# Attention over 16 batches: who copies a chunk's own keys, and where the steps of the triangular inverses stand

## What was changed

- The copy of a chunk's own keys into KS (`own_keys_of`) goes from GpSimd (`tensor_copy`) to ScalarE (`activation`, Copy), as the first thing of its slot.
- VectorE's steps of the inverses move: the first sum of `lane_eights` from the head of chunk 0's slot to chunk 7's, between the masks (`triangles`) and the second maximum; the solve steps from chunks 6 and 7 to chunks 5 and 6; the long sum of `lane_left` from chunk 2 to chunk 1.
- The 2048-element sums of `lane_left` and `lane_right` are each done as two of 1024 elements, the second of them behind the slot's second maximum; l_left and l_done now rise three times a batch.
- GpSimd's loop is written by batches: the same products, `normalise` behind the products of `lane_left`, `values_of` last, and no copies of keys between them.

```diff
@@ signals @@
-        l_left, l_done = sig("l_left", 4), sig("l_done", 4)
+        l_left, l_done = sig("l_left", 6), sig("l_done", 6)
@@ sync @@
-                    after(sp, it, l_done, 2 * (n + 1) + 1)
+                    after(sp, it, l_done, 3 * (n + 1) + 2)
@@ gpsimd @@
-            def own_keys_of(it, e):
-                n, c, a, q = chunk(e)
-                if c == 0:
-                    after(pool, it, f_in, n)
-                if c == 1:
-                    after(pool, it, score[1], e - 2)
-                else:
-                    after(pool, it, keys[1], 7 * ((e - 2) // NCH) + (e - 2) % NCH)
-                gate(pool, pool_passed)
-                pool.tensor_copy(KS[:, e % 2, :, CH * c:CH * (c + 1)], Fs[:, n % 2, :, a, 1, CH * q:CH * (q + 1)]).then_inc(own_keys.sem, 1)
-
...
-                for j in range(SL):
-                    n, c, _, _ = chunk(j)
-                    own_keys_of(it, j + 1)
-                    if c == 2:
-                        normalise(it, 2 * n - 1)
-                    elif c == 6:
-                        normalise(it, 2 * n)
-                    if c < 3:
-                        lanes(it, n + 1, c + 2)
-                    elif c == 6:
-                        lanes(it, n + 2, 0)
-                    elif c == 7:
-                        values_of(it, n + 1)
-                        lanes(it, n + 2, 1)
+                for n in range(NP2):
+                    lanes(it, n + 1, 2)
+                    lanes(it, n + 1, 3)
+                    normalise(it, 2 * n - 1)
+                    lanes(it, n + 1, 4)
+                    lanes(it, n + 2, 0)
+                    normalise(it, 2 * n)
+                    lanes(it, n + 2, 1)
+                    values_of(it, n + 1)
@@ vector @@
-            def lane_left(it, n, half):
-                s0 = 8 * half
-                after(dve, it, p_left, 2 * n + half)
-                dve.reduce_sum(A16[:, :, s0:s0 + 8], (lpB if half else lpA)[:, 0:128 * (16 - s0)].rearrange("p (t r s) -> p t r s", t=16, r=8), X).then_inc(l_left.sem, 1)
-
-            def lane_right(it, n, half):
-                s1 = 8 * (half + 1)
-                after(dve, it, p_right, 2 * n + half)
-                dve.reduce_sum(Xl[:, 16 + s1 - 8:16 + s1, 0:16], (lpA if half else lpB)[:, 0:128 * s1].rearrange("p (t r s) -> p t r s", t=8, r=16), X).then_inc(l_done.sem, 1)
+            def lane_left(it, n, part):
+
+                if part < 2:
+                    after(dve, it, p_left, 2 * n)
+                    ts = slice(8 * part, 8 * (part + 1))
+                    dve.reduce_sum(A16[:, ts, 0:8], lpA[:, 1024 * part:1024 * (part + 1)].rearrange("p (t r s) -> p t r s", t=8, r=8), X).then_inc(l_left.sem, 1)
+                else:
+                    after(dve, it, p_left, 2 * n + 1)
+                    dve.reduce_sum(A16[:, :, 8:16], lpB[:, 0:1024].rearrange("p (t r s) -> p t r s", t=16, r=8), X).then_inc(l_left.sem, 1)
+
+            def lane_right(it, n, part):
+
+                if part == 0:
+                    after(dve, it, p_right, 2 * n)
+                    dve.reduce_sum(Xl[:, 16:24, 0:16], lpB[:, 0:1024].rearrange("p (t r s) -> p t r s", t=8, r=16), X).then_inc(l_done.sem, 1)
+                else:
+                    after(dve, it, p_right, 2 * n + 1)
+                    t0 = 4 * (part - 1)
+                    dve.reduce_sum(Xl[:, 24 + t0:28 + t0, 0:16], lpA[:, 256 * t0:256 * (t0 + 4)].rearrange("p (t r s) -> p t r s", t=4, r=16), X).then_inc(l_done.sem, 1)
...
-                    if c == 0:
-                        lane_eights(it, n + 1, False)
                     weighed(it, j + 1)
                     peaks(it, j, 0)
                     hats(it, j + 1)
                     triangles(it, j + 2)
                     if c == 0:
                         lane_eights(it, n + 1, True)
+                    elif c == 1:
+                        lane_left(it, n + 1, 0)
                     elif c == 2:
-                        lane_left(it, n + 1, 0)
                         by_features(it, 2 * n - 1)
-                        lane_left(it, n + 1, 1)
+                        lane_left(it, n + 1, 2)
                     elif c == 3:
                         h2_of(it, 2 * n - 1)
                         lane_right(it, n + 1, 0)
                     elif c == 4:
                         lane_right(it, n + 1, 1)
+                    elif c == 5:
+                        for u in (6, 5, 4):
+                            lane_solve(it, n + 2, u)
                     elif c == 6:
                         by_features(it, 2 * n)
-                        for u in (6, 5, 4):
+                        for u in (3, 2, 1, 0):
                             lane_solve(it, n + 2, u)
                     elif c == 7:
                         h2_of(it, 2 * n)
-                        for u in (3, 2, 1, 0):
-                            lane_solve(it, n + 2, u)
+                        lane_eights(it, n + 2, False)
                     peaks(it, j, 1)
                     if c == 1:
+                        lane_left(it, n + 1, 1)
                         by_rows(it, 2 * n - 1)
+                    elif c == 4:
+                        lane_right(it, n + 1, 2)
                     elif c == 5:
                         by_rows(it, 2 * n)
@@ scalar @@
+            def own_keys_of(it, e):
+                n, c, a, q = chunk(e)
+                if c == 0:
+                    after(act, it, f_in, n)
+                if c == 1:
+                    after(act, it, score[1], e - 2)
+                else:
+                    after(act, it, keys[1], 7 * ((e - 2) // NCH) + (e - 2) % NCH)
+                act.activation(KS[:, e % 2, :, CH * c:CH * (c + 1)], Fs[:, n % 2, :, a, 1, CH * q:CH * (q + 1)], ACT.Copy).then_inc(own_keys.sem, 1)
...
+            own_keys_of(0, 0)
             with act.Fori(0, B // 2) as it:
                 for j in range(SL):
                     n, c, _, _ = chunk(j)
+                    own_keys_of(it, j + 1)
                     weigh(it, j, 0)
                     if c < NCH - 1:
                         move_keys(it, j, 0)
```

More of the change, by code:

```diff
@@ L791, in attend @@
         l_prod, l_solved, l_eights = sig("l_prod", 14), sig("l_solved", 14), sig("l_eights", 6)
-        l_left, l_done = sig("l_left", 4), sig("l_done", 4)
+        l_left, l_done = sig("l_left", 6), sig("l_done", 6)
         weight, moved, copied_w = [sig(f"weight{i}", SL) for i in range(2)], [sig(f"moved{i}", 14) for i in range(2)], sig("copied_w", 4)
         wT, wTq = sig("wT", SL, base=-1), sig("wTq", 8, base=-1)
-        own_keys, va_in, scaled = sig("own_keys", SL), sig("va_in", 2), sig("scaled", 4, base=-1)
+        own_keys = sig("own_keys", SL)
+        va_in, scaled = sig("va_in", 2), sig("scaled", 4, base=-1)
         l_scaled, p_eights, p_left, p_right = sig("l_scaled", 2), sig("p_eights", 8), sig("p_left", 4), sig("p_right", 4)
@@ L909, in _ @@
             load_rows(0, 0)
-            after(sp, 0, l_done, 1)
+            after(sp, 0, l_done, 2)
             store_inverses(0, 0)
@@ L1013, in lane_eights @@
                     after(pool, it, l_solved, 7 * n + 6)
-                    after(pool, it, l_done, 2 * (n - 1) + 1)
+                    after(pool, it, l_done, 3 * (n - 1) + 2)
                 for q in range(2):
@@ L1039, in lane_right @@
                 ts, s1 = slice(16 + 8 * half, 16 + 8 * (half + 1)), 8 * (half + 1)
-                after(pool, it, l_left, 2 * n + 1)
+                after(pool, it, l_left, 3 * n + 2)
                 sizes = [P, 8, 16, s1]
@@ L1073, in lanes @@
                     lane_right(it, n, 1)
-            own_keys_of(0, 0)
             for part in range(5):
@@ L1367, in _ @@
             lane_eights(0, 0, True)
[L1368 to L1371, removed]
+            for part in range(3):
+                lane_left(0, 0, part)
+            for part in range(3):
+                lane_right(0, 0, part)
             for u in range(6, -1, -1):
                 lane_solve(0, 1, u)
+            lane_eights(0, 1, False)
             weighed(0, 0)
```

## The program it belongs to

```python
q, k, v, w = ...                                   # per head; w is a normalised direction
C = einsum('bhtd,bhsd->bhts', w, w) * beta[:, :, None, :]
L = where(tri_s, C, 0.0) + eye(T)
Rhs = where(tri_s, einsum('bhtd,bhjd->bhtj', w, k), 0.0)
A = solve_triangular(L, Rhs, lower=True, unit_diagonal=True)
qw = where(tri, einsum('bhid,bhtd->bhit', q, w), 0.0)
S = einsum('bhid,bhjd->bhij', q, k) - einsum('bhit,bhtj->bhij', qw, beta[..., None] * A)
logits = where(tri, S * scale + (G[..., :, None] - G[..., None, :]), -1e30)
o = einsum('bhij,bhjd->bhid', softmax(logits), v)
out = o.transpose(0, 2, 1, 3).reshape(B, T, D) @ Wo
```

## The kernel as it stood

| | |
|---|---|
| median of the runs | 3107.0 us |
| the profiled execution, its own time | 3117.23 us |
| its span | 3115.5 us |
| mean granted clock of TensorE | 0.889 |
| busy share: PE, DVE, ACT, POOL | 84%, 44%, 32%, 40% |
| attention loop (first to last hats on TensorE) | 565.2 to 1564.4 us |
| 750 to 1000 us, inside that loop | PE 204.7 of 250 us busy, DVE 147.3, ACT 89.8, POOL 114.0; granted clock 0.84 |

### Profiler output for the unedited kernel

One profiled execution on the slowest core, in us unless ns is written; L12 is line 12 of the kernel. 1 busy time (PEld: TensorE's weight loads), 2 busy tenths in 40 slices (PEclk: granted clock), 3 DMA queues, 4 the chain that ended last, 5 costly groups with the idle time before them and its releaser, 6 DMA issues. The chain is left out here.

```text
span 3115.5 us, 83758 instructions
## 1 busy us (share of the span) xinstructions
PE 2622.8 (84%) x28894; PEld 2068.1 (66%) x28895; DVE 1362.5 (44%) x3763; ACT 983.3 (32%) x2052; POOL 1233.1 (40%) x1348
## 2 busy tenths in 40 slices
PE   5777762678887888887869998799999999999996
PEld 3555541566676767676657777577777777777774
DVE  3566553556565566655634444322222222222221
ACT  3665550233333333333333333112212212212211
POOL 4444343544444443454413333333333333333332
PEclk9999885788888888887878888899999999999998
DMA  2333335344344444534343232112212212212213
GB/s 51 95 114 96 92 104 113 76 92 94 89 99 101 84 99 91 109 82 99 81 116 102 81 103 87 49 32 32 33 32 32 34 32 32 34 32 32 33 32 77
DMA packets 435399, 225.88 MB, mean 73 GB/s; under 512 B 284955, under 2 KB 417520, under 8 KB 433090
## 3 DMA queue, kind: packets, MB, share of 16 engines
q1 hardware_dynamic: 399618, 180.35, 23.2%
q0 software_dynamic: 35584, 42.43, 9.0%
HBM read 138.94 MB, written 87.95 MB: 73 GB/s over the span
## 5 line engine op out<-in xcount | busy, mean ns | idle before, releaser
L1988 PE MATMUL pD<-W,hT 114*128 x1620 | 374.2, 380 | 6.4 <-DVE hT L2044 6.4
L1988 PEld LDWEIGHTS pD<-W,hT 114*128 114x128 f32 x1620 | 308.9, 191 | 68.7 <-issue 6.6
L1971 PE MATMUL pH<-W,xT 128*128 x1080 | 333.6, 451 | 1.3 <-ACT xT L2071 1.3
L1971 PE MATMUL pV<-W,xT 128*128 x1080 | 332.0, 450 | 0.0
L1430 ACT ACTIVATE Ps<-pS,nm 128x224 f32<-128x224 f32 (+7 forms) x512 | 167.2, 377 | 444.7 <-DVE nm L1297 444.2
L2076 ACT ACTIVATE sl<-pH 128x682 f32<-128x682 f32 x135 | 100.0, 741 | 616.4 <-PE pH L1971 616.4
L1176 PE MATMUL pS<-KS,Qh 64*64 64x32 f32 (+7 forms) x2048 | 219.0, 325 | 84.0 <-POOL KS L1000 47.4
L1971 PEld LDWEIGHTS pH<-W,xT 128*128 128x128 f32 x1080 | 205.2, 190 | 89.0 <-issue 3.4
L1971 PEld LDWEIGHTS pV<-W,xT 128*128 128x128 f32 x1080 | 194.3, 190 | 78.6
L1940 POOL DMA_INDIRECT sum_scratch<-y,sidx x135 | 214.9, 1592 | 70.9 <-issue 70.9
L1176 PEld LDWEIGHTS pS<-KS,Qh 64*64 64x64 f32 x2048 | 139.2, 152 | 121.4 <-issue 115.8
(11 more groups left out here) (275 smaller groups left out, 5470.1 us busy)
## 6 DMA issues: line engine op xcount, KB each, us to landing
heads_scratch<-FT SPq DMA_DIRECT2D x16, 1536.0 KB, 5.1
Fs<-heads_scratch SPq DMA_DIRECT2D x36, 512.0 KB, 5.4
W<-in_w SPq DMA_DIRECT2D x16, 684.0 KB
Fw<-heads_scratch SPq DMA_DIRECT2D x19, 512.0 KB, 5.1
Qb<-heads_scratch SPq DMA_DIRECT2D x72, 128.0 KB, 4.8
Wb<-heads_scratch SPq DMA_DIRECT2D x72, 128.0 KB, 4.4
xt_scratch<-NPs SPq DMA_DIRECT2D x72, 128.0 KB, 2.9
lane_M<-xt_scratch SPq DMA_DIRECT2D x18, 512.0 KB, 5.1
```

What stands on the lines that cost most here:

```text
L1971: last = mm(bank[:, i, 0:HH], xT[:, c, :], W12[:, DS(e, 1), c, m, i * HH:(i + 1) * HH].rearrange("p o n -> p (o n)"), start=(c == 0), stop ...
L1988: last = mm(pD[:, 0:D], hT[:, t, :], W3[:, DS(e, 1), t, :].rearrange("p o n -> p (o n)"), start=(t == 0), stop=(t == NHT - 1))
```

## Timing with the edit

The kernel now needs 3.4% less time.

The changed kernel takes 3000.59 us (median of 4 runs, 2990.43 to 3006.48), beside 3107.33 us of the kernel before (4 runs, 3105.93 to 3108.52): ratio 0.9657, 95% interval 0.9631 to 0.9683. It is 3.4% faster. The profiled executions have spans of 3115.5 and 3004.8 us, 110.7 us apart.

What follows compares the result with a forecast made beforehand. The prediction took TensorE, running the attention chunks in order, to end each chunk. From 3107 us it took 121 us of removed waits and added 16 us given back: about 3002, predicted as 3000 us, range 2968 to 3045.

Steps and rivals of the forecast that it cites:

- The keys: Attention stage: TensorE's 47.4 us of waiting for own keys copied by GpSimd goes entirely, once ScalarE copies them.
- UZ: Attention stage: TensorE's 43.4 us of waiting for UZ from VectorE goes entirely, as the sum into lane_A8 moves.
- OT: Attention stage: TensorE's 30.1 us of waiting for OT goes entirely, as the long sum no longer precedes its transposition.
- What is given back: Attention stage: four solve steps in chunk 6's slot and other small delays of maxima cost 1 us a batch, 16 us.
- The clock: TensorE's clock may rise a little with fewer stops; no size given, left in the range.

## Afterwards

### Why the time fell as predicted, and which steps were off

The forecast was 3000 us with a range of 2968 to 3045, and the kernel took 3000.59 us. The total agrees more closely than its terms do: several were off, and they cancelled. That part of the agreement is luck.

**The main cause.** TensorE ends each chunk of the attention (UZ and OT are operands that VectorE writes for it), and it stood still for three things that came late from engines with time to spare: the own keys, copied by GpSimd behind a product of 5.56 us; UZ, on VectorE behind a sum whose product GpSimd was still forming; and OT, on VectorE behind a sum of 2.24 us. These waits took 120.1 us of the stage's 1007.7 us (47.4, 42.6 and 30.1) and 25.3 us after the change. The stage became 90.5 us shorter, out of 110.7 us between the two profiled executions. That each half of the change gains by itself is shown: with the keys alone on ScalarE the stage was 41.3 us shorter, with the steps of the inverses alone in their new places 53.2 us. The halving of the long sums, the third thing in the change, gained nothing that can be seen: with them whole, the stage took 917.9 us beside 917.2 us, one trace each.

**The keys: right in kind.** The forecast took the wait for the keys as lost whole, since ScalarE waits for maxima for 439.3 us of the stage. The copies took 0.32 us each there, and in the changed kernel no wait is put down to them. But of the 47.4 us only 25.4 us of idle time went when the keys were moved alone; the rest returned as waits for UZ (up 8.8 us), as stops without a releaser (up 8.8 us) and as one of 3.6 us for the keys. About 4.1 of the 47.4 us could not be won this way: one of the 17 stops stands at a turn of the loop, where TensorE stopped for 3.3 to 5.1 us in the changed kernel too.

**UZ: 25.3 us too much.** The forecast removed this wait entirely. The stops of 3.3 to 4.7 us, which came every second batch and not in each, were 30.4 of the 42.6 us in the stage (43.4 in the forecast's wider window); they went with the sum that now stands a slot earlier. Two kinds stayed: 14.2 us in 16 stops behind the long sum of chunk 4's slot, which stands ahead of UZ whole (0.83 us mostly) or halved (0.89 us), and 11.1 us in 30 stops of 0.2 to 0.5 us.

**OT: right.** All 30.1 us went, since the long sum left chunk 2; with the keys alone moved and that sum in its old place they stayed, at 30.2 us.

**What is given back: 16 us forecast, at the wrong place.** The forecast put 1 us a batch on the solve steps moved into chunk 6 and other small delays of the maxima; no stop of TensorE is put down to the exponentials behind them. What grew were the waits that end in nothing that the profile shows, from 55.5 to 91.3 us, 35.8 us where the forecast had none (4.1 of these are the stop at the loop's turn under another name). With the loop's loads cut to a quarter of their partitions, and the data packets from 320847 to 147232, they were 56.0 us, or 66.5 us with three stops at the loop's turn that are put down to the keys there. TensorE's whole idle time was then 22.4 us lower, its busy time 18.5 us, the stage 40.9 us shorter. So as TensorE ceased to wait for the other engines, it waited more for something that the data transfers delay; its instructions are the likely candidate, which no run shows by itself. The net idle time gained is therefore 58.5 us, not 105.

**The clock: left out of the sum, and worth 32 us.** With the same matmuls TensorE was busy for 798.3 us in place of 830.3, at a mean granted clock of 0.88 in place of 0.84. In the kernel before, windows around the stop of 3.90 us (it ends at 882.92; columns: busy us of TensorE, clock, DMA share, GB/s) read:

```profile
878.00:883.00 5.00, 0.77 (x29) 0.61 0.66 135
883.00:888.00 5.00, 5.00 (x115) 0.50 0.04 6
888.00:893.00 5.00, 5.00 (x113) 0.52 0.02 4
893.00:898.00 5.00, 4.92 (x189) 1.00 0.21 36
```

For ten microseconds behind the stop the matmuls run at half clock or near it. The Trainium skill's page "TensorE: Matmul & The Clock Gate", in its section "What's actually happening", has the gate at either 1.2 or 2.4 GHz; the rows at 0.50 and 1.00 agree. It was not only the long stops: in the kernel before, the clock also fell behind 11 of the 16 stops for OT, of 1.5 to 2.0 us, and behind 15 of the 17 for the keys, mostly for about 3.4 us, where the stop of 3.90 us shows ten. Counted in windows of 1.25 us, the stage before spent about 319 us at the lower level of the clock, the changed one 218 us (208 in a second trace). Each half of the change gave its part: moving the keys alone took 15.9 us off the busy time, moving the steps of the inverses alone 17.8 us, 33.7 us together beside 32.0 us for the whole change.

Stops put back into the changed kernel on purpose gave less. With idle sums on VectorE that made eight stops of 2.4 to 2.84 us, the clock fell behind seven of them, but the stage's time at the lower level (about 227 us) and its busy time (798.0 us) stayed about what they were. With longer ones, 14 stops of 2.6 to 5.1 us, the busy time rose to 809.8 us, by 11.5 to 15.5 us, an estimate of 0.8 to 1.1 us a stop from one trace. So it is shown that the 32.0 us come from the change, and from both of its halves. That the removed stops did it, through the clock behind them, is what the windows suggest and the longer stops bear out in part; why stops of like length cost more in one place than in another is open.

**The routing stage: 22.7 us that cannot be credited to the change.** Behind the attention stands code that the change does not touch, and the first pair of traces has it at 383.0 and 360.3 us. A second trace of the changed kernel has it at 375.3 us, and three more kernels that hold the whole change at 380.2 to 383.2 us. So at least 15.0 us of the 22.7 are a difference between executions. The stage scatters with TensorE's granted clock in that stage (0.87 to 0.92). The cause of the scatter is open, also whether the change has a part in it: in the kernel before and in the two with one half of the change the stage took 380.9 to 383.0 us, one trace each. It is one source of the scatter of the whole: the changed kernel's runs lie between 2990.43 and 3006.48 us, and a later execution took 3023.43 us; the kernel before had 3105.93 to 3108.52 us beside the first and 3107.36 to 3123.01 us in seven later runs.

So the sum, for the two profiled executions, would have read: 94.8 us of waits removed, 36.3 us given back in other waits (together the 58.5), 32.0 us from the clock, and 22.7 us of scatter in another stage, less 2.9 us in the head: 110.3 of the 110.7 us. The forecast of 121 less 16, so 105 us, was meant for the attention stage alone, which gave 90.5 us; without the routing stage's scatter the hit would have been less close.

### What to carry to other kernels

Where an engine that runs in program order does two kinds of work, a short copy that the bottleneck waits for does not belong behind a product of 5.5 us: here the copy on an idle engine and the sums one slot ahead of their use took 90.5 us out of a stage of 1007.7 us. Do not book the removed waits one for one: of 94.8 us, 36 us came back as other waits that had been hidden behind them, and a trial with thinner transfers showed that those waits depend on the traffic. And when a stage with many stops of TensorE loses them, look at its busy time as well as its idle time, since the clock gives a part on top.

### What the runs showed of the hardware

- TensorE's stops without a visible releaser depend on the traffic of the data queues: 91.3 and 99.8 us in the stage, 320847 packets in the first of these traces (48.1% of the DMA engines), and 56.0 us, or 66.5 us with three stops named otherwise, at 147232 packets (23.5%). That part of a bottleneck's idle time answered to transfers that no engine was waiting for was not expected.
- The granted clock fell to its lower level behind stops of TensorE of 1.5 to 2.0 us (11 of 16), 1.0 to 4.1 us (15 of 17) and 3.3 to 4.7 us (all 8) in the kernel before. Eight stops of 2.4 to 2.84 us put into the changed kernel left the stage's busy time where it was (798.0 us), 14 stops of 2.6 to 5.1 us raised it by 11.5 to 15.5 us (809.8 us).
- The same code in the routing stage took 360.3 to 383.2 us in nine traces, and 360.3 and 375.3 us in two executions of one kernel.
